# A recommender tower in which ScalarE makes three of twenty half tables' marks in the later pairs

## The edit

From the second pair on (pair index 1 and up), the marks of halves 11, 14 and 18 are made by ScalarE instead of VectorE, in the two steps it already has: one Square a chunk of (row number - id), then one Relu over the half of 1 - square. Half 11 stands behind the first looked-up group's copy and the dense copy, half 14 behind the second group's copy, and half 18 behind the third group's copy, or, in pairs 1 and 2, ahead of the fourth's, behind the copies of the even tile's transposes. The first pair's list is written in halves instead of tables and names the same four. ScalarE's marks have a semaphore counted over all pairs; the load of the next pair's ids waits for both engines' marks.

```diff
--- before.py
+++ after.py
@@ -21,7 +21,8 @@
 SLOTS = 3
 EARLY = 3
 PACE_LEAD = 0.7
-MARKED_BY_ACT = (3, 6)
+MARKED_BY_ACT = (6, 7, 12, 13)
+LATER_BY_ACT = (11, 14, 18)
 PIECES = 4
 FLIP_BANKS = 3
 MARK_CHUNKS = 28
@@ -157,8 +158,8 @@
         s_hi = sem("tables_hi")
         s_lo = sem("tables_lo")
         s_marked = sem("half_tables_marked")
-        s_marked_first = sem("first_half_tables_marked_by_act")
-        s_squared = sem("first_squares")
+        s_marked_by_act = sem("half_tables_marked_by_act")
+        s_squared = sem("squares")
         s_looked = sem("half_tables_looked_up")
         s_flip = sem("groups_flipped")
         s_kept = [sem("even_tiles_groups_kept"), sem("odd_tiles_groups_kept")]
@@ -221,14 +222,24 @@
         def quads_of(r):
             return range(QUADS) if r < pairs - 1 else range(QUADS // 2) if r == pairs - 1 else range(QUADS // 2, QUADS)
 
-        BY_ACT = [2 * s + x for s in MARKED_BY_ACT for x in range(2)]
+
+        def by_act(i):
+
+            return LATER_BY_ACT if i else MARKED_BY_ACT
+
+        def marked_by_act(i, h):
+
+            return sum(len(by_act(e)) for e in range(i)) + len([b for b in by_act(i) if b <= h])
+
+        def marked_by_dve(i, h):
+
+            return HALVES * i + h + 1 - marked_by_act(i, h)
 
         def marked(i, h):
 
-
-            if i == 0 and h in BY_ACT:
-                return s_marked_first, BY_ACT.index(h) + 1
-            return s_marked, HALVES * i + h + 1 - len([b for b in BY_ACT if HALVES * i + h > b])
+            if h in by_act(i):
+                return s_marked_by_act, marked_by_act(i, h)
+            return s_marked, marked_by_dve(i, h)
 
         def places_of(i):
 
@@ -274,7 +285,8 @@
 
 
                 if i:
-                    sp.wait_ge(*marked(i - 1, 2 * of.stop - 1))
+                    sp.wait_ge(s_marked, marked_by_dve(i - 1, 2 * of.stop - 1))
+                    sp.wait_ge(s_marked_by_act, marked_by_act(i - 1, 2 * of.stop - 1))
                 sp.dma_start(id_cols[:, of, :], ids_in_pairs[i:i + 1, of, :].broadcast_to(
                     [P, of.stop - of.start, 2 * P])).then_inc(s_cols[g], 16)
 
@@ -617,7 +629,7 @@
                 if s == 0:
                     dve.wait_ge(s_rows, 16)
                 for h in (2 * s, 2 * s + 1):
-                    if h not in BY_ACT:
+                    if h not in MARKED_BY_ACT:
                         mark(0, h)
             dve.wait_ge(s_w1_parts, 16 * 2)
             nc.vector.tensor_tensor(w1d_sb[:, :], w1d_sb[:, :], w1b_sb, ALU.add).then_inc(s_w1d, 1)
@@ -629,7 +641,8 @@
                 if i >= 2:
                     lay_out(2 * i - 1)
                 for h in range(AHEAD, HALVES):
-                    mark(i, h)
+                    if h not in LATER_BY_ACT:
+                        mark(i, h)
                     if i == 1 and h == AHEAD + 3:
                         lay_out(1)
                 lay_out(2 * i)
@@ -687,6 +700,8 @@
 
             def keep_lookups(i, groups):
                 for k in groups:
+                    if 0 < i < EARLY and k == 3:
+                        mark_by_act(i, 18)
                     if i == 1 and k == 0:
                         keep_pairs(0)
 
@@ -694,8 +709,13 @@
                     keep_looked(i, k)
                     if i and k == 0:
                         keep_dense(i)
+                        mark_by_act(i, 11)
                     if i >= 2 and k == 1:
                         keep_pairs(2 * i - 1)
+                    if i and k == 1:
+                        mark_by_act(i, 14)
+                    if i >= EARLY and k == 2:
+                        mark_by_act(i, 18)
                     if i == 1 and k == 2:
                         keep_pairs(1)
 
@@ -703,34 +723,37 @@
                 for k in groups:
                     keep(t, k)
 
-            def mark_first(h):
+            def mark_by_act(i, h):
 
 
                 s, x = h // 2, h % 2
                 half = N_CHUNKS[s] // 2
 
-                act.wait_ge(s_cols[s // COLS], 16)
-                act.wait_ge(s_rows, 16)
-                if h >= MARKS_BACK[h]:
-
-                    act.wait_ge(s_looked, h - MARKS_BACK[h] + 1)
+                act.wait_ge(s_cols[s // COLS if i <= 1 else 0], 16 * (i + 1))
+                if i == 0:
+                    act.wait_ge(s_rows, 16)
+                g = HALVES * i + h
+                if g >= MARKS_BACK[h]:
+
+                    act.wait_ge(s_looked, g - MARKS_BACK[h] + 1)
                 for c in range(half):
                     nc.scalar.activation(
                         marks[0:R[s], MARKS_AT[h] + c, :], id_cols[0:R[s], s, :], ACT.Square,
                         bias=row_no[0:R[s], s, half * x + c:half * x + c + 1], scale=-1.0).then_inc(s_squared, 1)
 
-                act.wait_ge(s_squared, sum(SIZES[b] for b in BY_ACT[:BY_ACT.index(h) + 1]))
+                act.wait_ge(s_squared, sum(SIZES[b] for e in range(i) for b in by_act(e))
+                            + sum(SIZES[b] for b in by_act(i) if b <= h))
                 half_marks = marks[0:R[s], MARKS_AT[h]:MARKS_AT[h] + half, :]
                 nc.scalar.activation(half_marks, half_marks, ACT.Relu, bias=1.0, scale=-1.0
-                                     ).then_inc(s_marked_first, 1)
+                                     ).then_inc(s_marked_by_act, 1)
 
             for s in range(LOOKED_UP):
 
                 act.wait_ge(s_raw[place(s)], 16 * (1 if s < PLACES else 2))
                 nc.scalar.copy(hi[s][0:R[s], :, :], waiting(s)[0:R[s], :, :]).then_inc(s_hi, 1)
-                if s in MARKED_BY_ACT:
-                    mark_first(2 * s)
-                    mark_first(2 * s + 1)
+                if 2 * s in MARKED_BY_ACT:
+                    mark_by_act(0, 2 * s)
+                    mark_by_act(0, 2 * s + 1)
                 if s == IN_FEATS + 1:
 
                     act.wait_ge(s_lo, IN_FEATS)
```

## What the kernel has to compute

```python
e = stack([tbl_f[ids[:, f]] for f in range(26)], axis=1)          # 2048 x 26 x 128
combined = concatenate([dense[:, None, :], e], axis=1)             # 2048 x 27 x 128
inter = einsum('bfd,bgd->bfg', combined, combined)[:, TRIU_I, TRIU_J]   # 351 pair products
h = concatenate([dense, inter, dense], axis=1)                     # 2048 x 607
h = maximum(h @ W_top1 + b_top1, 0)                                # 512
h = maximum(h @ W_top2 + b_top2, 0)                                # 256
y = h @ W_top3                                                     # 2048 x 1
```

## Baseline

| | |
|---|---|
| time, median of 3 runs | 380.72 us (379.66 to 381.41) |
| the profiled execution's own time | 382.16 us |
| its span in the trace | 379.7 us, mean granted clock 0.996 |
| TensorE busy (matmul) | 351.1 us, 92% |
| VectorE busy | 257.0 us, 68%; of it marks 207.0 us |
| ScalarE busy | 135.6 us, 36% |
| GpSimd busy | 245.7 us, 65% |
| chain that ended last | TensorE 73%, VectorE 13%, ScalarE 5% |

### Its profile

How to read it: one execution, slowest core, us unless ns; L and a number is a source line. 1 busy time by engine, 2 the same in 40 slices (tenths; PEclk the granted TensorE clock), 3 DMA queues, 4 the chain that set the end, 5 groups by cost and what they waited for, 6 DMA issues and landing times.

```text
span 379.7 us, 14259 instructions
## 1 busy us (share of the span) xinstructions
PE 351.1 (92%) x6336; PEld 316.5 (83%) x6336; DVE 257.0 (68%) x732; ACT 135.6 (36%) x222; POOL 245.7 (65%) x260
## 2 busy tenths in 40 slices
PE   0786988999999997999999999999999999999996
PEld 0675877988799885998899887998889988998886
DVE  2999898914998086980899439990799619991220
ACT  2897222334133342213432244213433243322332
POOL 5777777777777777777777676676677666730000
PEclk9999999999999998999999999999999999999999
DMA  7974522142222322223222311223122312210000
GB/s 230 413 272 126 197 54 60 50 126 55 57 54 72 107 52 63 78 59 119 52 53 56 113 51 52 77 51 119 52 53 51 118 51 53 52 35 3 3 2 2
DMA packets 14014, 31.73 MB, mean 84 GB/s; under 512 B 5389, under 2 KB 6413, under 8 KB 13954
## 3 DMA queue, kind: packets, MB, share of 16 engines
q0 software_dynamic: 8192, 16.79, 16.5%
q1 hardware_dynamic: 5762, 14.04, 10.4%
HBM read 30.81 MB, written 0.01 MB: 81 GB/s over the span
## 4 chain that ended last, share of the span: by engine, by line
PE 73%; DVE 13%; ACT 5%; issue 3%; DMA 3%; POOL 1%; SPq 1%; DVEq 0%
PE flip_ps L395 30%; PE gram_ps L417 12%; DVE marks L603 11%; PE mlp_ps L446 11%; PE flip_ps L375 8%; PE mlp_ps L455 7%; PE mlp_ps L448 4%; DMA feats<-small_rows 2%; ACT marks L718 2%; ACT hi L730 2%; PE pairs_ps L428 1%; POOL emb L357 1%; DMA emb<-tbl,idx 1%; ACT feats L650 1%; DVE dots L581 1%
## 5 line engine op out<-in xcount | busy, mean ns | idle before, releaser
L357 POOL DMA_INDIRECT emb<-tbl,idx x256 | 245.5, 959 | 91.2 <-issue 55.8
L603 DVE TENSOR_SCALAR marks<-id_cols,row_no 125x256 fp32r<-125x256 int16 x672 | 207.0, 385 | 4.4 <-PE flip_ps L395 4.4
L395 PE MATMUL flip_ps<-marks,hi 125*128 125x256 f32 x688 | 169.3, 288 | 14.0 <-DVE marks L603 13.9
L395 PE MATMUL flip_ps<-marks,lo 125*128 125x256 f32 x688 | 165.9, 283 | 0.2 <-issue 0.2
L395 PEld LDWEIGHTS flip_ps<-marks,hi 125*128 125x128 f32 x688 | 131.3, 191 | 17.9 <-issue 15.1
L395 PEld LDWEIGHTS flip_ps<-marks,lo 125*128 125x128 f32 x688 | 131.5, 191 | 0.0
L581 DVE STREAM_TRANSPOSE dots<-gram_ps 128x864 f32<-128x864 f32 (+1 forms) x32 | 25.3, 827 | 97.1 <-PE gram_ps L417 97.1
L650 ACT COPY feats<-flip_ps 128x512 f32<-128x512 f32 x40 | 33.1, 827 | 120.4 <-PE flip_ps L395 117.5
L417 PEld LDWEIGHTS gram_ps<-feats 128*27 128x27 f32 x4096 | 44.5, 104 | 23.3 <-issue 20.4
L567 ACT COPY feats<-flip_ps 128x512 f32<-128x512 f32 x64 | 44.8, 722 | 45.9 <-PE flip_ps L375 45.9
L417 PE MATMUL gram_ps<-feats 128*27 128x27 f32 x4096 | 53.6, 192 | 5.1 <-issue 4.0
(11 more groups left out here) (25 smaller groups left out, 67.3 us busy)
## 6 DMA issues: line engine op xcount, KB each, us to landing
emb<-tbl,idx POOLq DMA_INDIRECT x256
id_cols<-ids_in_pairs SPq DMA_DIRECT2D x6, 640.0 KB
feats<-small_rows SPq DMA_DIRECT2D x5, 512.0 KB, 7.5
id_cols<-ids_in_pairs SPq DMA_DIRECT2D x4, 256.0 KB, 6.0
dense_sb<-dense_columns SPq DMA_DIRECT2D x4, 256.0 KB, 9.2
w1p_sb<-w_pairs SPq DMA_DIRECT2D x1, 702.0 KB
hT<-small_rows SPq DMA_DIRECT2D x1, 640.0 KB, 12.4
w1p_sb<-small_rows SPq DMA_DIRECT2D x1, 640.0 KB, 14.7
```

The lines of the kernel that those rows point to most:

```text
L357: nc.gpsimd.indirect_dma_start(emb[:, v, (f - 1) * P:f * P], None, tables[order[f - 1]][:, :], bass.IndirectOffsetOnAxis(ap=idx[:, t, orde ...
L395: last = nc.tensor.matmul(flip_ps[:, m % FLIP_BANKS, 2 * (s % 2):2 * (s % 2) + 2, :], part[s][0:R[s], half * x + c, :], marks[0:R[s], MARK ...
L603: last = nc.vector.tensor_scalar(marks[0:R[s], MARKS_AT[h] + c, :], id_cols[0:R[s], s, :], row_no[0:R[s], s, half * x + c:half * x + c + 1 ...
```

## Timing with the edit

About level: a run takes 0.46% less time than it did.

| | before | after |
|---|---|---|
| median of 16 runs each | 380.77 us (379.04 to 383.01) | 379.31 us (377.66 to 382.77) |
| the profiled execution's own time | 382.16 us | 379.94 us |
| its span in the trace, mean granted clock | 379.7 us, 0.996 | 378.0 us, 0.991 |
| VectorE busy | 257.0 us | 226.9 us |
| ScalarE busy | 135.6 us | 198.3 us |

The ratio of the times is 0.9954, with a 95% interval of 0.9935 to 0.9974: the change makes the kernel faster, by just under half a per cent: 1.75 us by the ratio, 1.46 us between the two medians.

The account below looks back on a forecast made before the run. TensorE was taken as the bound behind the first pair. From 380.7 us, 0.6 us for late pairs and part of up to 1 us for the clock came off, early losses being taken up: 380.0 us, range 378.3 to 382.4.

Parts of the forecast that it names:

- TensorE bounds the kernel: Behind the first pair, TensorE was said to work almost without a gap and to be the bound where the change acts.
- VectorE decides only at the end of late lookups: VectorE's marks decide in few places: fifth pair's lookups take 21.0 us, against 20.7 us in the last pair.
- the late pairs win 0.3 us, twice: In late pairs' lookups, where the chain runs through VectorE's marks, the change wins 0.3 us, twice: -0.6 us.
- ScalarE's marks come in time in late pairs: In a late pair, half 11 is ready 3 us, half 14 some 1.0 and half 18 some 1.2 us before TensorE's use.
- the copy of the third group slides by 0.9 us: In the second pair, half 14 stands ahead of this copy, at 68.87 us, which slides by about 0.9 us.
- the second and third pairs lose 0.8 and 1.0 us: Half 14 stands ahead of copies freeing banks for transposes; TensorE loses about 0.8 us in the second pair, 1.0 in the third.
- the wait for gathered rows takes that loss up: The DMA wait of 2.6 us near 147 us takes up the 1.8 us lost in the second and third pairs.
- sparing the dip of the granted clock: A shorter pause near 147 us may spare the clock dip behind it (0.90 in that slice), worth up to 1 us.
- The forecast of a gain within half a per cent: Whole kernel: chance 0.72 of a time within 0.5% of before, 0.14 of faster by over 0.5%, 0.14 of slower.

## Looking back

### Why the time came out as it did, and what the prediction had right and wrong

**The main cause.** In the late pairs of the kernel before, VectorE's marks for the last halves come just too late for TensorE. With ScalarE marking in the late pairs alone the kernel took 378.24 us against 380.64, ratio 0.9935, all of the gain of the whole change (378.23 us on the same chip). With 11 of these 14 chunks a pair simply not made and ScalarE left as it was, it took 378.07 us against 380.70, ratio 0.9938: what counts is VectorE's queue. And with only the five chunks of half 18 moved it took 378.41 us, ratio 0.9946: the queue has to be shortened by a little, not by all fourteen chunks.

**Where TensorE lost the time.** TensorE's weight loads in the kernel before, fifth pair (start us, us, idle before and what ended it), around the last half of the lookups and at the end of the first pair products:

```profile
213.19 0.19 PEld L395 LDWEIGHTS flip_ps<-marks,hi 125*128 125x128 f32 x1 [0.27 <-DVE marks L603]
216.31 0.78 PEld L417 LDWEIGHTS gram_ps<-feats 128*27 128x27 f32 x63 [0.33 <-issue]
217.30 0.10 PEld L417 LDWEIGHTS gram_ps<-feats 128*27 128x27 f32 x1 [0.21 <-issue]
```

The first line is the wait that one expects: the last half's marks end at 213.14 us, and its first product starts at 213.20 us, 0.35 us behind the one before, where products of this kind otherwise follow at 0.12 us: 0.23 us lost, 0.17 us at the half ahead of it, and 0.1 us more at the product behind each of the two, 0.6 us in all. In TensorE's waits for matmuls these holes don't show, since a product's bar of 0.28 us reaches over them.

The third line is a second bill that goes with the same lateness. The last of 64 weight loads stands 0.21 us behind the others, with no engine to blame. Where the last marks came late, in the fifth to seventh pairs of the kernel before and of the kernel with the early pairs alone changed, the first 64 pair products took 1.18 to 1.22 us; in the same pairs of the six profiles where they came earlier, 0.74 to 0.90 us. A wait need not show: in the sixth pair of the kernel before, the last mark was ready 0.23 us ahead of its half's first product, and the products took 1.19 us.

How the one leads to the other stays open. The load behind the break comes 4.16, 4.21 and 4.13 us after VectorE's last mark in the kernel before, and 4.14 to 4.16 us after it with the early pairs changed, where the break stands ahead of the 64th, the 62nd and the 63rd load. Such a distance would fit TensorE's instructions being handed out at a fixed pace from the moment its semaphore is met: with 82 products and their loads, 164 instructions, in between, 25 ns each would be an estimate from these distances. The pair products are so short (64 of them in 0.74 us with their loads, 6 ns an instruction) that they would use up any lead. The Trainium skill, "TensorE: Matmul & The Clock Gate", section "Architectural detail: the array is 16× 32×32, not 1× 128×128", gives TensorE a queue of 64 instructions, which could be the lead that is lost. No run here varies or shows that queue. And three readings speak against taking the fixed pace as shown. The distance from the first of the 64 loads to the last is as constant, 0.97 to 1.01 us. In the fourth pair, with the early pairs alone changed, the last half came just as late, but the 64th load came after 3.93 us, with a break of 0.2 us at the 53rd and none at the end. And breaks of 0.1 to 0.24 us inside the 64 loads stand elsewhere too, with the marks 3 us early: at the 48th load in the fifth to seventh pairs of the changed kernel, at the 55th in its third. The first two of these lines are of the kernel with the early pairs alone changed, the third of the changed kernel:

```profile
168.29 0.19 PEld L409 LDWEIGHTS flip_ps<-marks,hi 125*128 125x128 f32 x1 [0.27 <-DVE marks L617]
171.39 0.88 PEld L431 LDWEIGHTS gram_ps<-feats 128*27 128x27 f32 x64 [0.33 <-issue]
216.00 0.78 PEld L429 LDWEIGHTS gram_ps<-feats 128*27 128x27 f32 x64 [0.33 <-issue]
```

Another explanation, that the load of the next ids slows TensorE there, fell: with that load moved back to its old moment in the changed kernel the products took 0.79 us instead of 1.20 and the time stayed at 378.13 us.

**Step by step:**

- That TensorE bounds the kernel and that VectorE decides only at the end of late lookups: right, but for the pair products behind those lookups, which its late marks go with too.
- That the late pairs win 0.3 us, twice, 0.6 us in all: the place was right, the size was wrong by four times; with the late pairs alone changed the kernel took 2.4 us less, and its trace has 2.16 us of it between the first lookup of the fourth pair and that of the eighth (174.79 us in the kernel before, 172.63 us in that one): 1.11 us in lookups, 1.05 us in the stages behind them. One part of the miss is a misread start. The lookups of the fifth pair were put at 21.0 us, from 193.62 us; their first product starts at 193.25 us, so they took 21.40 us, and after the change 20.77 us. A second part is that the sixth pair was thought free because its chain didn't pass through VectorE; its lookups won 0.29 us as well in the changed kernel, all of it at their second product, which started 0.57 us behind the first before and 0.28 us after. That gap is hardly VectorE's doing: with marks left out it was there as well (0.5 us from start to start). The third part was not in the sum at all: the stage behind the lookups, 22.24 to 21.95 us in the fifth pair, which lies in its first 64 pair products (1.20 to 0.88 us).
- That ScalarE's marks come in time in late pairs, by 1.0 and 1.2 us: right; in the fifth pair they are 1.1 us early in both cases, and TensorE never waits for them there. Without them the kernel was no faster than with them.
- That the copy of the third group slides by 0.9 us in the second pair, and that the second and third pairs lose 0.8 and 1.0 us: direction right. The copy slid by 1.2 us. The third pair's lookups went from 23.1 us to 23.5 or 23.6 us in every profile with the early marks, 0.5 us, half of the forecast; the second pair's took 29.1 to 29.9 us in the profiles without them and 29.9 to 30.9 us with them, so its loss can't be told from their spread. Two waits of 0.3 to 0.4 us for ScalarE's copies appear.
- That the wait for gathered rows takes that loss up: the wait did shrink, from 2.6 us to 0.5 us or less in the profiles with the early marks. How much of that is owed to the early marks is open, as those profiles also have a low clock between 30 and 40 us, which delays TensorE too: with half 18 moved in the late pairs alone, and such a clock, the wait was 0.8 us, and with marks left out in the late pairs alone, and such a clock, there was none. With the early pairs alone changed the kernel took 381.19 us against 380.64, ratio 1.0023 (0.9999 to 1.0047), so the early part brings nothing, and that it costs something is likely but not certain.
- That sparing the dip of the granted clock behind the wait is worth up to 1 us: not borne out. The dip near 150 us did go, but the clock was low between 30 and 40 us instead (0.66 to 0.83), in all profiles but two, and those two are the ones that dipped near 150 us. So the dip moved, and no profile shows what it is worth to be without one. Two other executions of the changed kernel had a mean granted clock of 1.000; they took 377.66 and 377.71 us, where those at 0.995 took 376.96 to 379.89 us, which shows no clear gain. Whether an early dip pushes out the late one, by bringing TensorE later to the gathered rows, or both have one cause, stays open; the kernel with marks left out, whose early pairs are as before, had the early dip too, so the change doesn't make it.

The sum was 380.0 us and the measured time 379.31 us: the change was worth 1.5 to 1.75 us where 0.7 us was forecast. The forecast of a gain within half a per cent held narrowly (ratio 0.9954); in a second set of runs of the same kernel the gain was past it (ratio 0.9940, 0.9912 to 0.9968). The term of the late pairs was four times too small, and the clock's bonus of up to 1 us, which was counted as 0.1 us, didn't come. So the time fell into the range with the place right and the size wrong.

### What to carry to other kernels

When two engines run a producer and consumer at nearly the same pace, look at the last items of the stage in the weight loads' waits, and count the stage from the consumer's first instruction; in the fifth pair the late last halves cost 0.6 us in their own stage and 0.3 us in the one behind. Then move the least work that restores a lead: 5 of 86 chunks did here nearly what 14 did, and the marks moved in the early pairs, where nothing waited for VectorE, only delayed copies that TensorE waits for. A gap at very short matmuls that no semaphore explains may go with a late semaphore some microseconds before. Compare pairs and kernels in which that semaphore comes late and early; a constant distance between the two is not enough, since other distances in a fixed stream of instructions are as constant.

### What the runs showed of the hardware that was not expected

Very short matmuls paid for marks that had come late some 4 us before: 64 products of 27 columns took 1.18 to 1.22 us in six pairs of two kernels, with a last break in their weight loads 4.13 to 4.21 us after VectorE's last mark; with the last mark earlier they took 0.74 to 0.90 us in the fifth to seventh pairs. Breaks of up to 0.24 us inside such runs of 64 appeared with early marks too, and their cause is open. A mean granted clock of 0.995 or 0.996 of a whole execution hides a stretch of 3.4 us at half the clock (0.83 over 10 us), and where that stretch lies, near 148 us or near 34 us, differs between profiles of kernels whose code up to there is the same. In the profile of the changed kernel it lasted 6.8 us, and the first pair's lookups took 35.0 us instead of 33.1; the wait for gathered rows took up a part of that, but the fourth pair's first lookup still came 1.6 us later than before (150.65 against 149.10 us).
